# Attention layer of a two-layer GNN: one one-hot over 64 targets per eight tiles, sums of a group in PSUM, softmax over 32 tiles, eight gathered groups kept

## What was changed

Layer 1 gets a second form, the narrow path. It is taken when the flag that already chose the fast path of layer 0 holds and, in addition, no group of eight tiles spans more than 64 targets (`flag[:, 3:4]`, WIN = 64). Otherwise the old code runs (`general`). In the narrow path:

- Targets are counted from the first target of the group (`gbase`), not of the tile. The one-hot for the sums is one operation of 8 x 64 columns per group (`windows1`), the turned one has 64 partitions (`turned_windows`), and one window of 64 rows of xr is loaded per group instead of eight of 128. The local targets are broadcast to 64 partitions.
- PE sums the eight tiles of a group into one PSUM window of 68 x 64, DVE adds it to the accumulator (`add1`). The carries L713 to L743 and ACT's copies L1148 are gone; POOL zeroes the accumulator ahead.
- The softmax runs once per four groups: 32 tiles x 4 heads are 128 rows, one scan each forwards and backwards, one turn, one exponential, one turn back, a copy of the weights into SBUF by ACT, one rescaling of the accumulator (`rescale1`).
- The messages lag the row addition by five groups (LAGC) instead of two, the add by six instead of three, and gathered rows are kept for eight groups (RGS). Messages multiply two operands in SBUF. PE has two buffers for rows. Indices are loaded for four groups at a time. A body of the loops has eight groups.
- The setup writes a second table of local targets (`locg_rows`, counted from the group's first target); the middle part reads `dst` again for the one-hot's operand.

The diff, cut to its core, in the order flag, SP, POOL, pieces of DVE's work, one step of DVE (j is set in the first step of every four), one step of PE:

```diff
+RGS = 8
+SGG = 4
+SGT = SGG * GT
+WIN = C
+LAGC = 5
...
+            link(v.tensor_reduce(flag[:, 3:4], small[0:1, 0:GROUPS], AX.X, ALU.max))
+            v.tensor_scalar(flag[:, 3:4], flag[:, 3:4], float(WIN - 1), None, ALU.is_le)
...
+            sp.dma_start(locg_rows.rearrange("(b p) e -> p b e", p=T), blocks(locg_b)).then_inc(locg_out, 16)
...
+            def narrow1(i):
...
+                    if s % SGG == 1 and not (isinstance(i, int) and (i * 2 + b == 0 or i * 2 + b + 1 >= NSG)):
+                        for r in range(SGG):
+                            sp.wait_ge(gathered1[(1 - b) * SGG + r], (i + b) * (16 * GT))
+                        sp.dma_start(idx1[:, 1 - b, :], src_cols[:, bass.ds((i * 2 + b + 1) * SGT, SGT)]).then_inc(idx1_in[1 - b], 16)
+                    wait(sp, g_made, n - SLOTS + 1)
+                    sp.dma_start(eat1[:, slot, :], edge_rows[bass.ds(n * T, T), :]).then_inc(edge_in[slot], 16)
+                    sp.dma_start(locr1[:, slot, :], locg_rows[bass.ds(n * GT, GT), :].rearrange(
+                        "t e -> (t e)").partition_broadcast(WIN)).then_inc(edge_in[slot], 16)
+                    sp.dma_start(xrw1[:, slot], xr_table[bass.ds(bases[s], WIN)]).then_inc(edge_in[slot], 16)
...
+            def narrow1(i):
...
+                    wait(pool, msg_set, n - RGS + 1)
+                    pool.wait_ge(idx1_in[b], 16 * (i + 1))
+                    pool.sem_inc(slot_free, 1)
+                    for t in range(GT):
+                        at = s % SGG * GT + t
+                        g.indirect_dma_start(out=gbuf1[:, s, t, :], out_offset=None, in_=xl_table,
+                                             in_offset=bass.IndirectOffsetOnAxis(ap=idx1[:, b, at:at + 1], axis=0)
+                                             ).then_inc(gathered1[s], 16)
...
+                g.memset(acc1, 0.0).then_inc(acc1_zero, 1)
...
+            def windows1(c, b):
+
+                wait(dve, summed[1], c - 1)
+                at = bass.ds(c * GT, GT)
+                v.tensor_tensor(oh1[:, b], locg[:, at].unsqueeze(2).to_broadcast([T, GT, WIN]),
+                                iota_b[:, 0:WIN].unsqueeze(1).to_broadcast([T, GT, WIN]), ALU.is_equal).then_inc(oh_set[1], 1)
...
+            def add1(w, b, base):
+
+                wait(dve, summed[1], w + 1)
+                wait(dve, acc_set[1], w)
+                to = acc1[:, bass.ds(base, WIN)]
+                v.tensor_tensor(to, to, sums1_ps[b], ALU.add).then_inc(acc_set[1], 1)
+
+            def messages1(c, s):
+
+                slot = (s - LAGC) % RGS
+                v.tensor_tensor(msg1[:, slot % 2, :, 0:C].rearrange("p t (h c) -> p t h c", h=H),
+                                gbuf1[:, slot].rearrange("p t (h c) -> p t h c", h=H),
+                                wts1[:, slot // SGG, slot % SGG * GT * H:(slot % SGG + 1) * GT * H].rearrange(
+                                    "p (t h) -> p t h", h=H).unsqueeze(3).to_broadcast([T, GT, H, HC]),
+                                ALU.mult).then_inc(msg_set, 1)
...
+            def narrow1(i, s, bases):
...
+                if c is not None:
+                    windows1(c, (s - LAGC) % 2)
+                if w is not None:
...
+                    add1(w, (s - LAGC - 1) % 2, bases[s])
+                if j is not None:
+                    scans_first(j, b, i + s // SGG)
+                if n is not None:
+                    wait(dve, logits_set, n)
+                    dve.wait_ge(gathered1[s], 16 * GT * (i + 1))
+                    dve.wait_ge(g_made, n + 1)
+                    v.tensor_tensor(lr1, ps_g[:, s % 2, :], gbuf1[:, s].rearrange("p t c -> p (t c)"), ALU.add).then_inc(row_set, 1)
+                if j is not None:
+                    scans_tiles(j)
+                if n is not None:
+                    dve.wait_ge(row_set, n + 1)
+                    v.scalar_tensor_tensor(lr1, lr1, SLOPE, lr1, ALU.mult, ALU.max).then_inc(leaky_set, 1)
...
+                if c is not None:
+                    dve.wait_ge(w_set, super1(i, s - LAGC, 0) + 1)
+                    messages1(c, s)
...
+            def narrow1(i, s):
...
+                rows1(i, s, 1)
...
+                targets1(i, s, 1)
...
+                    for t in range(GT):
+                        last = m.matmul(sums1_ps[slot % 2], msg1[:, slot % 2, t, :], oh1[:, slot % 2, t, :],
+                                        start=(t == 0), stop=(t == GT - 1))
+                    last.then_inc(summed[1], 1)
```

More of the change, by code:

```diff
@@ L149, in gnn_kernel @@
         tails = sb("tails", [GT * H, GT])
+        gbase = sb("gbase", [T, GROUPS], I16)
+        locg = lastm
+        chain_back = alone[0:H, :]
         resc = sb("resc", [GT * H, GT])
@@ L174, in gnn_kernel @@
         part3 = dsum[:, 0:C]
-        flag = sb("flag", [1, 4])
+        flag = sb("flag", [1, 5])
         flag_i = sb("flag_i", [1, 1], I32)
@@ L233, in gnn_kernel @@
         hist_ps = ps_e[0:GT * H, 3 * T:3 * T + 1]
+        fwd1, segmax1 = small[:, 0:T], small[:, T:2 * T]
+        diff1, expt1 = small[:, 2 * T:3 * T + 1], small[:, 3 * T + 1:4 * T + 2]
+        lt1_ps = ps_s[:, 0, 0:T]
+        wt1_ps = ps_s[:, 0, GE // 2:GE // 2 + T]
+        sums1_ps = [ps_s[0:CD, 1, b * GE // 2:b * GE // 2 + WIN] for b in range(2)]
+        tails1_ps = ps_x[0:H, 0, 0:2 * SGT]
+        joint1_ps = ps_x[:, 0, 2 * T:2 * T + 2]
+        base8_ps = ps_x[:, 0, 0:BLK]
+        resc1_ps = ps_x[0:CD, 1, 0:1]
         def blocks(ap):
@@ L1041, in layer1, with general @@
                     v.tensor_reduce(lg[:], lr.rearrange("p (k c) -> p k c", c=HC), AX.X, ALU.add).then_inc(logits_set, 1)
-            each_body(dve, lambda i: [layer1(i, s) for s in range(SLOTS)])
-            for s in range(3):
-                layer1(BODIES, s)
+            def general():
+                general_loop()
+                mid()
+                v.memset(start[:, :, T:T + 1], 0.0).then_inc(consts_f, 1)
+                dve.wait_ge(consts_f, 2)
+                one_hot_t(0, 0, 0)
+                each_body(dve, lambda i: [layer1(i, s) for s in range(SLOTS)])
+                for s in range(3):
+                    layer1(BODIES, s)
+                dve.sem_inc(v_step, 1)
+                steps[0] += 1
@@ L1048, in num, with again @@
+            linked = steps[0]
+            def again():
+                steps[0] = linked
+                general()
+            either(dve, ENG.DVE, narrow, again)
             def num(c):
@@ L1312, in _ @@
             last.then_inc(rows_ps, 1)
+            pe.wait_ge(base8_set, 1)
+            m.matmul(base8_ps, base8[:], blocks(dst_f)[:, :, 0], start=True, stop=True).then_inc(base8_made, 1)
             def turn_rows(c, to):
@@ new lines, in rows1, with targets1 @@
+            def rows1(i, s, lead):
+                n = group1(i, s, -lead)
+                if n is None:
+                    return
+                pe.wait_ge(edge_in[(s + lead) % SLOTS], 48 * uses4(i, s, -lead))
+                wait(pe, row_set, n - 1)
+                m.matmul(ps_g[:, (s + lead) % 2, :], eat1[:, (s + lead) % SLOTS, :], web[:], start=True, stop=False)
+            def targets1(i, s, lead):
+                n = group1(i, s, -lead)
+                if n is None:
+                    return
+                b = (s + lead) % 2
+                pe.wait_ge(oht_set, n + 1)
+                for t in range(GT):
+                    for k in range(3):
+                        last = m.matmul(ps_g[:, b, t * C:(t + 1) * C], oht1[:, b, t * T:(t + 1) * T],
+                                        xrw1[:, (s + lead) % SLOTS, k, :], start=False, stop=(t == GT - 1 and k == 2))
+                last.then_inc(g_made, 1)
@@ L1477, in _, with narrow @@
+            def narrow():
+                fast_bodies(pe, fast0)
+                mid()
+                pe.wait_ge(consts_f, 2)
+                rows1(0, 0, 0)
+                targets1(0, 0, 0)
+                each_body1(pe, lambda i: [narrow1(i, s) for s in range(RGS)])
+            either(pe, ENG.PE, narrow, general)
+            pe.wait_ge(layer1_done, 1)
             for c in range(ENDS + 1):
```

472 lines of the change are left out of this document (377 added, 95 removed).

## The computation

```python
src, dst = edge_index[0], edge_index[1]
xl = (x @ W_l + b_l).reshape(n, HEADS, C)
xr = (x @ W_r + b_r).reshape(n, HEADS, C)
e = (edge_attr @ W_e).reshape(-1, HEADS, C)
g = leaky_relu(xl[src] + xr[dst] + e, 0.2)
logits = einsum('ehc,hc->eh', g, att)
amax = segment_max(logits, dst, n)
ex = exp(logits - amax[dst])
denom = segment_sum(ex, dst, n)
alpha = ex / (denom[dst] + 1e-16)
msg = xl[src] * alpha[..., None]
out = segment_sum(msg, dst, n).reshape(n, HEADS * C) + bias
# then a batch norm over the nodes and gelu(out + x)
```

## The kernel as it stood

| | us |
|---|---|
| median of 3 runs | 9862.93 |
| lowest, highest | 9854.51, 9889.42 |
| span of the profiled execution | 9787.5 |
| PE busy in it | 5133.9 (52%) |
| DVE busy | 5161.8 (53%) |
| ACT busy | 2397.9 (24%) |
| POOL busy | 5437.5 (56%) |

### Its profile

How to read it: one execution, slowest core, us unless ns; L and a number is a source line. 1 busy time by engine, 2 the same in 40 slices (tenths; PEclk the granted TensorE clock), 3 DMA queues, 4 the chain that set the end, 5 groups by cost and what they waited for, 6 DMA issues and landing times. The chain is left out here.

```text
span 9787.5 us, 157681 instructions
## 1 busy us (share of the span) xinstructions
PE 5133.9 (52%) x31828; PEld 3590.5 (37%) x31828; DVE 5161.8 (53%) x19274; ACT 2397.9 (24%) x7137; POOL 5437.5 (56%) x5367
## 2 busy tenths in 40 slices
PE   3355555555555557345455555455555555555554
PEld 2233333333333335233333333334343433433343
DVE  5444444444444444456555555555565655655566
ACT  1333333333333333111111111111111111111111
POOL 6555555555555552555555555556565655655562
PEclk5577777766777766666666666666666666666665
DMA  2211111111111111323233333233333332333332
GB/s 69 59 20 20 20 20 20 20 19 19 20 20 19 19 20 33 74 65 73 67 72 72 70 70 71 64 71 73 71 72 70 73 70 69 73 70 71 71 74 42
DMA packets 908193, 509.88 MB, mean 52 GB/s; under 512 B 706779, under 2 KB 768350, under 8 KB 907627
## 3 DMA queue, kind: packets, MB, share of 16 engines
q1 hardware_dynamic: 730812, 330.07, 13.5%
q0 software_dynamic: 176016, 178.88, 9.9%
q10 hardware_dynamic: 1308, 0.29, 0.0%
HBM read 489.75 MB, written 18.71 MB: 52 GB/s over the span
## 5 line engine op out<-in xcount | busy, mean ns | idle before, releaser
L524 POOL DMA_INDIRECT ring<-xl_table,idx x3232 | 3264.4, 1010 | 2623.7 <-DVE ring L984 1452.8
L524 POOL DMA_INDIRECT ring<-agg_table,idx x2016 | 2011.9, 998 | 1506.0 <-PE ps_s L1341 694.3
L1148 ACT ACTIVATE arena<-ps_s 68x128 f32 (+1 forms) x5248 | 1428.0, 272 | 4524.5 <-DVE ps_s L743 2584.6
L1341 PE MATMUL ps_s<-ring 128*68 128x128 f32 (+1 forms) x10496 | 2228.8, 381 | 383.9 <-issue 358.2
L1341 PEld LDWEIGHTS ps_s<-ring 128*68 128x68 f32 (+1 forms) x10496 | 1811.7, 203 | 706.7 <-issue 647.2
L698 DVE TENSOR_TENSOR ring<-loc,iota_b 128x508 f32<-128x508 bf16 (+1 forms) x907 | 833.3, 920 | 1207.5 <-remote 1099.0
L1453 PE MATMUL ps_x<-tails,by_head 32*4 32x8 f32 x808 | 77.3, 166 | 1284.5 <-DVE tails L970 1059.9
L1014 DVE TENSOR_TENSOR ring<-ps_g,ring 128x512 f32<-128x512 f32 x404 | 276.1, 683 | 804.1 <-remote 774.2
L1453 PEld LDWEIGHTS ps_x<-tails,by_head 32*4 32x4 f32 x808 | 43.0, 78 | 1704.0 <-issue 1704.0
L1368 PE MATMUL ps_g<-ring,hs 128*128 128x192 bf16 x4116 | 505.0, 290 | 186.2 <-issue 132.9
L1449 PE MATMUL ps_g<-web,ring 128*128 128x512 f32 x808 | 593.5, 824 | 14.9 <-DMA ring<-start_rows 14.9
(11 more groups left out here) (224 smaller groups left out, 7140.3 us busy)
## 6 DMA issues: line engine op xcount, KB each, us to landing
ring<-xr_table SPq DMA_DIRECT2D x3232, 48.0 KB
ring<-loc_rows SPq DMA_DIRECT2D x404, 256.0 KB
ring<-xl_table,idx POOLq DMA_INDIRECT x3232
ring<-agg_table,idx POOLq DMA_INDIRECT x2016
ring<-in_edge_rows_dram SPq DMA_DIRECT2D x404, 64.0 KB
idx<-in_src_cols_dram SPq DMA_DIRECT2D x656, 4.0 KB
ring<-start_rows SPq DMA_DIRECT2D x404, 8.0 KB
xr_table<-ring SPq DMA_DIRECT2D x25, 187.5 KB
```

The costliest lines, as they stand in the source:

```text
L524: g.indirect_dma_start(out=gbuf[:, s, t, :], out_offset=None, in_=table, in_offset=bass.IndirectOffsetOnAxis(ap=idx[:, s, t:t + 1], axis=0 ...
L1148: a.activation(acc[:, bass.ds(bases[t], T)], ps_s[0:rows, b, t * T:(t + 1) * T], ACT.Copy).then_inc(acc_set[layer], 1)
L1341: last = m.matmul(ps_s[0:rows, b, t * T:(t + 1) * T], rows_of(t), oh[:, b, t, :], start=True, stop=True)
```

## A guess before measuring

Bound: a loop of waits, gathers for DVE and DVE for PE's late hand-over; POOL would be next. Sum: 9787.5 − 5714.8 + 404 × 10.8 + 6 + 5 = 8446, + 75.4 = 8521; predicted 8520 us, range 8240 to 9100.

## On the chip

New time over old: 0.942, so faster.

The changed kernel takes 9292.57 us (median of 5 runs, 9272.78 to 9386.83) against 9873.38 before (5 runs): ratio 0.942, 95% interval [0.940, 0.945]. Faster, by 5.8%, where 13.6% was forecast; the time lies above the stated range. The profiled execution is the slowest of the five; the other four take 9272.78 to 9298.23.

What follows compares the result with a forecast made beforehand.

Steps and rivals of the forecast that it cites:

- The 75.4 us "outside the span": Difference between the profiled span of the kernel before, 9787.5 us, and its median, 9862.93, added to the forecast.
- the loop over PE: Layer 1, messages to sums, hand-over, add and back: 9.2 to 12.0 us a group, 9.7 as value, under POOL's 10.8.
- The first rival: Layer 1: PE's loop stays longer than POOL's period, 11.5 up to 12.6 us a group, 8725 to 9250 us; chance 0.25.
- the signs named for it: Gathers waiting for the messages, and DVE waiting before the add, put down to the sums or to "remote".
- the fifth rival: Layer 1: a group spans over 64 targets, so the old path runs, 9860 to 9880 us, the same; chance 0.02.
- POOL's part: Layer 1: a group's eight gathers with their issue take POOL 10.49 us, read from the kernel before.
- The value of 10.8: Layer 1's period in us a group, set by POOL: 9.98 alone plus DVE's holds, between 10.5 and 11.0.
- DVE: Layer 1: DVE's work falls to 5.9 us a group instead of 8.09, which frees no time by itself.
- The third rival: Layer 1: DVE operations with two SBUF inputs hold gathers up in full, 12.66 us a group, 9270 us; chance 0.05.
- The fourth rival: Layer 1: the 64-partition turned one-hot loses quick weight loads on PE, 14.82 us a group, 10,146 us; chance 0.04.
- Zeroing the accumulator: On POOL, 12.8 us inside its 172.29 us wait for the table; 13 us if it came uncovered.
- the setup: Writing the second table of local targets costs 4 us, at most 10 with added DVE operations; 6 taken.

Runs made afterwards that it cites:

- e1: The changed kernel with two memsets of 480 columns on POOL after the eight gathers of each group: 8981.64 us, ratio 0.908.
- e4: The changed kernel with four of the eight gathers of each group left out: 7262.14 us.
- e16: The changed kernel with all gathers of layer 1 left out and 16 memsets of 480 columns per group on POOL instead: 8618.03 us.
- e8: The changed kernel with each gather fetching 16 instead of 64 channels of each of its 128 rows: 9282.23 us.

## Looking back

### Why the prediction was wrong

*The sum.* Against the profiled execution: layer 1 was put at 4362 us and took 5216, 854 more. Before layer 1 I had 3940, and it begins at 4030.85, 91 later. Most of it is layer 0, whose loop the change leaves alone: its last gather is at 3848.17 in this execution and at 3760.62 in that of the kernel before, 88 us apart. The other profiles of the changed kernel have it at 3757 to 3775 (e1 to e4) or at 3817 to 3842 (the rest), and e11, the kernel before with a gap in layer 1 alone, at 3830.34, so this part is a spread between executions. The granted clock goes with it: from 400 to 3700 us it is 0.71 or 0.72 where layer 0 ends early and 0.68 to 0.70 where it ends late. The 75.4 us "outside the span" weren't there: e11 begins layer 1 70 us later than the profile of the kernel before, 4004.66 against 3934.32. Behind the last gather 143 were expected and 137 came. 854 + 91 - 73 - 6 = 866 is the whole difference to 9386.83.

*The step that failed* is "the loop over PE", and in it the sentence that the hand-over is 7.96 us "if nothing of it shrinks". I took 7.96 as an upper bound, and 6.1 as the value, from a kernel in which POOL stopped after 8 or so gathers in every group. I had a warning in hand: the hand-over was late while gathers ran, and on time when they were silent. (That those 4 us have the same cause is not shown; e11 speaks against it.) I then let POOL run without stops and kept the delay fixed. In the changed kernel the longest wait ahead of the add is 25.8 us and the mean 6.9. The first rival (PE's loop is longer than POOL's period) is what happened, in kind, with the signs named for it; its upper end of 12.6 us was too low, because its price was taken from a state of POOL that the change itself did away with. (Its terms at their worst sum to 7.96 + 2.3 + 1.75 = 12.0; nothing in the working gives 12.6. The list of what the range leaves out also forgets the fifth rival.)

*POOL's part* of 10.49 us was right (10.48 in the changed kernel; 10.9 in e1_pause1, where DVE waits for nothing but gathers). The value of 10.8 would thus have been about the period had PE kept up.

*DVE*: 5.9 us a group forecast, 1408.46 us in 271.25 groups measured, 5.2. *The third rival* (the messages' two SBUF operands hold the gathers up) fell: a gather takes 1013 ns in the mean, 1011 before, and L1230 682 against 672. The Trainium skill's rule (SBUF — State Buffer, "Who interferes with whom") holds here for single gathers, as the one of 2.51 us that starts at 7055.31 beside L1230 and L1323 with both inputs in SBUF, but it isn't what set the time. *The fourth rival* fell: a load of 64 partitions takes 111 ns in the mean (125 with 128), the 24 matmuls 0.91 to 1.46 us where nothing holds them back. The Trainium skill (TensorE: Matmul & The Clock Gate, "LDWEIGHTS (loading the stationary operand)") has the time go by columns and not by rows; this run agrees, with 128 columns in both and 111 ns for half the rows. *The fifth* fell: the new lines ran. Zeroing the accumulator took 10.62 us and POOL then still waited 58.12 for the table: covered, as said. The first gather of layer 0 comes 2.3 us later (286.85), where 6 were taken for the setup.

*The granted clock* fell from 0.63 to 0.57 in layer 1, which I hadn't foreseen; one fp32 record of L1854 takes 0.999 us instead of 0.825. It didn't set the time: e1_pause1 has 0.57 too, with PE's waits gone.

### What to carry to other kernels

A delay that is read beside one state of another engine is no bound once the change alters that state: ask what the change makes the neighbour do (here: run on without stopping), and let the price run with it. A deeper ring isn't free; with gathers issued by POOL in long unbroken runs, what PE hands over arrived more than 20 us late here, and then a pause of 1.25 to 1.45 us per eight gathers, on the engine that looks like the bottleneck, made the kernel faster. The sign to look for is an engine whose single instructions come about 1 to 3 us apart with "issue" as the cause, and waits put down to "remote", both ending a few us after the gathers stop.

### What the runs showed of the hardware that I had not expected

- Gathers issued by POOL without a gap hold back PE's and SP's instructions and PE's hand-over, more the longer the run: two target matmuls start 0.04 us apart beside the first four gathers and 2.3 to 2.5 beside the 25th to 32nd, and 16 pass in 1.03 us after the run; SP's issues take 0.7 us late in such a run. Of the 83 waits over 10 us ahead of the add, 73 end more than 1 us after POOL's last gather, 3.6 us in the median of all. DVE's instructions keep their length (L1315 687 ns; 693 before).
- One gap of 1.45 us per eight gathers prevents it, one of 1.25 nearly; gaps of 0.67 us don't, even twice as often. POOL busy with memsets does no harm (e16: add waits 15.3 us against 1867.4).
- It goes with the gathers and not with their bytes: with a quarter of them (e8) a gather takes 1038 ns instead of 1013 and the add still waits 1975.0 us. Whether the issuing on POOL does it or the row copies that follow, and which path they share with the two engines, no run here shows.
